# Second-attention probabilities scaled on VectorE in the later images, one full-width transfer for each first-layer weight, and new instruction orders, in an eight-core vision-transformer kernel

### What is the reference?

```python
h = tokens(x) + pos_embed                       # 197 tokens of 192 numbers for each image
# attention 1: 8 heads of 96, with a bias by distance
q, k, v = [einsum('bse,hed->bhsd', layernorm(h), w) for w in (w_q, w_k, w_v)]
attn = softmax(q @ k.T * d ** -0.5 + pos_bias(rel_emb))
h = h + einsum('bhsd,hde->bse', attn @ v, w_o)
# attention 2: 12 heads of 64; q and k are normalised per head, heads are gated
qkv = layernorm(h) @ qkv_w + qkv_b
attn = softmax(layernorm(q) * scale @ layernorm(k).T)
h = h + (gates * (attn @ v)) @ proj_w + proj_b
```

### What was edited?

`scale` of the second attention goes to VectorE for images 3 to 7 (60 heads, of which 12 were there before); GpSimd keeps the rest. Where the engine changes between one head and the next, `scale` waits for the head before. Each first-layer weight comes in one transfer of 128 partitions x 1152 numbers (the 64 lower rows folded into two halves side by side), and not in one of 128 and one of 64 partitions; `rel_emb` comes in one transfer of 112 partitions, not in three. `w1_high` and `w1_low` write the lower part in two halves. All five lists are new; of each its beginning is shown, and of VectorE's the end too.

```diff
 PE_WORK = """
-tok:0.0 tok:1.0 x1t:0.0 warm_up2:0.0 turn_rel:0.0 tok:2.0 tok:3.0 x1t:1.0 x1t:2.0 warm_up3:0.0 x1t:3.0 v1:0.0
-score:a0.2 score:a0.3 qk1:0.8 qk1:0.9 turn_p:a0.0 score:a0.4 tok:4.0 qk1:0.10 qk1:0.11 score:a0.5 mix:a0.0
-turn_p:a0.1 tok:5.0 score:a0.6 score:a0.7 turn_p:a0.2 mix:a0.1 turn_p:a0.3 tok:6.0 score:a1.0 turn_p:a0.4
-score:a1.1 turn_p:a0.5 v1:1.0 mix:a0.2 mix:a0.3 turn_p:a0.6 score:a1.2 mix:a0.4 mix:a0.5 score:a1.3 turn_p:a0.7
...
+tok:0.0 tok:1.0 x1t:0.0 warm_up2:0.0 turn_rel:0.0 tok:2.0 tok:3.0 x1t:1.0 x1t:2.0 x1t:3.0 warm_up3:0.0 v1:0.0
+score:a0.2 score:a0.3 qk1:0.8 qk1:0.9 score:a0.4 turn_p:a0.0 tok:4.0 score:a0.5 qk1:0.10 qk1:0.11 turn_p:a0.1
+mix:a0.0 tok:5.0 score:a0.6 score:a0.7 turn_p:a0.2 mix:a0.1 turn_p:a0.3 tok:6.0 score:a1.0 turn_p:a0.4
+score:a1.1 turn_p:a0.5 mix:a0.2 mix:a0.3 turn_p:a0.6 mix:a0.4 score:a1.2 mix:a0.5 score:a1.3 turn_p:a0.7 v1:1.0
...
 ACT_WORK = """
 split_hi1:0.0 w1_high:0.0 split_hi1:1.0 w1_high:0.1 split_hi1:2.0 split_hi1:3.0 w1_high:0.2 v_copy:0.0
 v_copy:0.1 qk_copy:0.0 qk_copy:0.1 qk_copy:0.2 qk_copy:0.3 qk_copy:0.4 qk_copy:0.5 exps:a0.0 qk_copy:0.6
-qk_copy:0.7 exps:a0.1 qk_copy:0.8 pt_copy:a0.0 qk_copy:0.9 exps:a0.2 w2_high:0.0 qk_copy:0.10 qk_copy:0.11
-exps:a0.3 pt_copy:a0.1 w2_high:0.1 exps:a0.4 exps:a0.5 ctx_copy:a0.0 ctx_copy:a0.1 pt_copy:a0.2 exps:a0.6
-w2_high:0.2 pt_copy:a0.3 pt_copy:a0.4 exps:a0.7 exps:a1.0 ctx_copy:a0.2 pt_copy:a0.5 ctx_copy:a0.3 exps:a1.1
...
+qk_copy:0.7 exps:a0.1 qk_copy:0.8 qk_copy:0.9 exps:a0.2 pt_copy:a0.0 w2_high:0.0 exps:a0.3 qk_copy:0.10
+qk_copy:0.11 pt_copy:a0.1 w2_high:0.1 exps:a0.4 exps:a0.5 ctx_copy:a0.0 ctx_copy:a0.1 pt_copy:a0.2 exps:a0.6
+w2_high:0.2 pt_copy:a0.3 pt_copy:a0.4 exps:a0.7 pt_copy:a0.5 ctx_copy:a0.2 ctx_copy:a0.3 exps:a1.0 exps:a1.1
...
 DVE_WORK = """
-positions:0.0 new_h:0.0 normalise1:0.0 new_h:1.0 sum_distances:0.0 split_lo1:0.0 sum_distances:0.1
-normalise1:1.0 extend_distances:0.0 w1_low:0.0 new_h:2.0 new_h:3.0 split_lo1:1.0 normalise1:2.0 normalise1:3.0
-w1_low:0.1 split_lo1:2.0 split_lo1:3.0 v_copy:0.0 w1_low:0.2 v_copy:0.1 head_means:0.0 maxes:a0.0 maxes:a0.1
-maxes:a0.2 recip:a0.0 recip:a0.1 scale_affine:0.0 maxes:a0.3 head_means:0.1 recip:a0.2 new_h:4.0 maxes:a0.4
...
+positions:0.0 new_h:0.0 normalise1:0.0 new_h:1.0 split_lo1:0.0 sum_distances:0.0 sum_distances:0.1
+normalise1:1.0 w1_low:0.0 extend_distances:0.0 new_h:2.0 new_h:3.0 split_lo1:1.0 normalise1:2.0 normalise1:3.0
+w1_low:0.1 split_lo1:2.0 scale_affine:0.0 split_lo1:3.0 v_copy:0.0 w1_low:0.2 v_copy:0.1 head_means:0.0
+maxes:a0.0 maxes:a0.1 maxes:a0.2 recip:a0.0 head_means:0.1 maxes:a0.3 recip:a0.1 recip:a0.2 maxes:a0.4 new_h:4.0
...
+maxes:f7.0 maxes:f7.1 scale:f6.11 gate_logits:7.0 gates_select:7.0 maxes:f7.2 maxes:f7.3 gates_scale:7.0
+recip:f7.0 recip:f7.1 scale:f7.0 scale:f7.1 maxes:f7.4 maxes:f7.5 recip:f7.2 recip:f7.3 scale:f7.2 scale:f7.3
+recip:f7.4 recip:f7.5 scale:f7.4 maxes:f7.6 maxes:f7.7 scale:f7.5 recip:f7.6 scale:f7.6 output:9.0 recip:f7.7
+maxes:f7.8 maxes:f7.9 scale:f7.7 recip:f7.8 scale:f7.8 output:10.0 recip:f7.9 maxes:f7.10 maxes:f7.11 scale:f7.9
+recip:f7.10 scale:f7.10 recip:f7.11 scale:f7.11 output:11.0 output:12.0
 POOL_WORK = """
-rsqrt1:0.0 rsqrt1:1.0 rsqrt1:2.0 rsqrt1:3.0 centre:0.0 centre:0.1 scale:a0.0 scale:a0.1 scale:a0.2 centre:0.2
-scale:a1.0 scale:a1.1 scale:a1.2 rsqrt2:0.0 scale:a1.3 scale:a1.4 rsqrt1:6.0 scale:a1.5 scale:a1.6 scale:a1.7
-bias_h1:0.0 bias_h1:1.0 rsqrt2:1.0 rsqrt2:2.0 rsqrt_qk:0.0 rsqrt_qk:0.1 scale:a2.0 bias_h1:2.0 scale:a2.1
...
+rsqrt1:0.0 rsqrt1:1.0 rsqrt1:2.0 rsqrt1:3.0 centre:0.0 centre:0.1 scale:a0.0 centre:0.2 scale:a0.1 scale:a0.2
+scale:a1.0 scale:a1.1 scale:a1.2 rsqrt2:0.0 scale:a1.3 rsqrt1:6.0 scale:a1.4 scale:a1.5 scale:a1.6 scale:a1.7
+rsqrt_qk:0.0 bias_h1:0.0 bias_h1:1.0 rsqrt2:1.0 rsqrt2:2.0 rsqrt_qk:0.1 scale:a2.0 bias_h1:2.0 scale:a2.1
...
 SP_WORK = """
-first_pos:0.0 load_x:0.0 first_tok:0.0 store_positions:0.0 load_x:1.0 first_rel:0.0 load_x:2.0 first_wv:0.0
-move_h:0.0 load_x:3.0 move_h:1.0 load_positions:2.0 load_positions:3.0 first_wq:0.0 first_wk:0.0
-write_distances:0.0 load_w2:0.0 read_distances:0.0 load_w2:0.1 load_wo:0.0 load_x:4.0 load_biases:0.0 load_x:5.0
-load_positions:4.0 load_positions:5.0 move_h:2.0 load_x:6.0 move_h:3.0 move_bias:0.0 load_positions:6.0
...
+first_pos:0.0 first_tok:0.0 load_x:0.0 store_positions:0.0 load_x:1.0 first_rel:0.0 first_wv:0.0 load_x:2.0
+load_x:3.0 load_positions:3.0 load_positions:2.0 move_h:1.0 move_h:0.0 first_wq:0.0 move_h:2.0 load_biases:0.0
+first_wk:0.0 write_distances:0.0 load_w2:0.0 read_distances:0.0 load_w2:0.1 load_x:4.0 load_positions:5.0
+load_positions:4.0 load_x:5.0 load_wo:0.0 move_h:3.0 load_x:6.0 move_bias:0.0 load_positions:6.0 load_x:8.0
...
-SCALED_LATE = IMAGES * (AH + FH) - 12
+SCALED_BY_DVE = 3
 WARM_UP = (20, 6, 16, 10)
 KEEP_WARM = 4
 W1_ORDER = [2, 0, 1]
 FIRST_W1 = ["first_wv", "first_wq", "first_wk"]
 
-STAGED_AT = [slice(n * AH * AD, (n + 1) * AH * AD) for n in (2, 3, 0)]
-REL_AT = slice(AH * AD, 2 * AH * AD)
+W1_STAGED = AH * AD + AH * AD // 2
 W2_ORDER = [1, 0]
 BIAS_ROW, ONES_ROW = 64, 96
 W2_ROWS = (128, BIAS_ROW + 1)
 W2_HALF = [slice(0, W2_W // 2), slice(W2_W // 2, W2_W)]
-REL_1 = 2 * MAX_DIST - 1 - 128
-REL_PARTS = [(0, 0, 128), (1, 0, 64), (1, 64, REL_1)]
+REL_ROWS = (112, 2 * MAX_DIST - 1 - 112)
 
 
 SKEWED = 16
@@ -610,10 +608,10 @@
 
 
         stage_a = qk2[:, 0:2, :].rearrange("p t e -> p (t e)")
-        stage_c = values[:, 0:4 * V_W]
+        stage1 = [qk2[:, :, :].rearrange("p t e -> p (t e)")[:, n * W1_STAGED:(n + 1) * W1_STAGED] for n in range(3)]
         stage2 = (stage_a[:, 0:W2_W], late[:, 0:W2_W])
         setup_mean = h1b[2][:, 0:2 * 2 * FH].rearrange("p (n h) -> p n h", n=2)
-        rel_rows = [st[:, REL_AT].rearrange("p (h d) -> p h d", h=AH) for st in (stage_a, stage_c)]
+        rel_rows = [values[:, n * AH * AD:(n + 1) * AH * AD].rearrange("p (h d) -> p h d", h=AH) for n in range(2)]
         rel_sum = h1b[3][:, 0:2 * AH].rearrange("p (n h) -> p n h", n=2)
         rel_rep = h1b[3][:, 64:64 + 2 * COPIED * AH].rearrange("p (n c h) -> p n c h", n=2, c=COPIED)
         ext = probt[0][0:COPIED * AH, :, :].rearrange("p t k -> p (t k)")[:, 0:ext_w]
@@ -700,10 +698,14 @@
             if value > 0:
                 eng.wait_ge(sem_, value)
 
+        def by_dve(head):
+
+            return not head.att and head.img >= SCALED_BY_DVE
+
         def scale(eng, n):
 
             eng.wait_ge(s_rec, n + 1)
-            if n >= SCALED_LATE:
+            if n > 0 and by_dve(HEADS[n]) != by_dve(HEADS[n - 1]):
                 eng.wait_ge(s_prob, n)
             pr = prob[n % 4][:, :, 0:SEQ]
             eng.tensor_tensor(pr, pr, rec[n % 4][:, :].unsqueeze(2).to_broadcast([ROWS, TILES, SEQ]),
@@ -717,12 +719,17 @@
             eng.tensor_tensor(w2[2 * i + 1][rows, cols], stage2[i][rows, cols], w2[2 * i][rows, cols].bitcast(F32),
                               ALU.subtract).then_inc(s_w2lo[i], 1)
 
+        def w1_half(k, half):
+
+            at = (2 * k + half) * (AH // 2) * AD
+            return slice(at, at + AH // 2 * AD)
+
         def w1_pairs(k, tile, staged):
 
             if k == 2:
                 return [(tile, staged)]
-            chunks = tile.rearrange("e (g c r) -> e g c r", g=GROUPS, c=IN_GROUP)
-            heads = staged.rearrange("e (g h d) -> e g h d", g=GROUPS, h=IN_GROUP + 1)
+            chunks = tile.rearrange("e (g c r) -> e g c r", c=IN_GROUP, r=AD + THIRD)
+            heads = staged.rearrange("e (g h d) -> e g h d", h=IN_GROUP + 1, d=AD)
             return [(chunks[:, :, :, 0:AD], heads[:, :, 0:IN_GROUP, :]),
                     (chunks[:, :, :, AD:], heads[:, :, IN_GROUP, :].rearrange("e g (c r) -> e g c r", c=IN_GROUP))]
 
@@ -823,15 +830,11 @@
 
             def load_rel():
 
-                for i, a, b in REL_PARTS:
-                    sp.dma_start(rel_rows[i][a:b, :, :].rearrange("r h d -> r (h d)"),
-                                 rel_emb[128 * i + a:128 * i + b, :]).then_inc(s_rel, 16)
+                sp.dma_start(values[0:REL_ROWS[0], 0:2 * AH * AD], rel_emb).then_inc(s_rel, 16)
 
             def load_w1(n):
 
-                k, w = ((2, w_v), (0, w_q), (1, w_k))[n]
-                for dst, a, b in ((stage_a, 0, 128), (stage_c, 128, DIM)):
-                    sp.dma_start(dst[0:b - a, STAGED_AT[k]], w[a:b, :]).then_inc(s_stage1[n], 16)
+                sp.dma_start(stage1[n], (w_v, w_q, w_k)[n]).then_inc(s_stage1[n], 16)
 
             def load_w2(i, a, b):
 
@@ -981,11 +984,9 @@
 
                 pe.wait_ge(s_rel_sum, 2)
                 m = COPIED * AH
-                nc.tensor.transpose(bank_s[0][0:m, 0:128], rel_rep[:, 0, :, :].rearrange("p c h -> p (c h)"),
-                                    ident[:, 0:128]).then_inc(s_rel_t, 1)
-                nc.tensor.transpose(bank_s[1][0:m, 0:REL_1],
-                                    rel_rep[0:REL_1, 1, :, :].rearrange("p c h -> p (c h)"),
```

(109 more changed lines are left out.)

333 lines of the change are left out of this document (146 added, 187 removed).

### What did one profiled run look like?

How to read it: one execution, slowest core, us unless ns; L and a number is a source line. 1 busy time by engine, 2 the same in 40 slices (tenths; PEclk the granted TensorE clock), 3 DMA queues, 4 the chain that set the end, 5 groups by cost and what they waited for, 6 DMA issues and landing times.

```text
span 510.3 us, 11356 instructions; the slowest of 8 cores (505.0 to 510.3 us)
## 1 busy us (share of the span) xinstructions
PE 498.2 (98%) x3511; PEld 442.4 (87%) x3511; DVE 344.3 (67%) x1220; ACT 392.8 (77%) x1320; POOL 228.7 (45%) x243
## 2 busy tenths in 40 slices
PE   7979999999999999999999999999999999999997
PEld 7869999989998998999898988898988888787786
DVE  1683577577876767566866867636578667878883
ACT  1259997678977796778978887798878798768884
POOL 6003854254736633164455634353544735656300
PEclk9889999999999999999999999999999999999999
DMA  7877120302001213011001020110010200210200
GB/s 193 218 162 231 50 76 10 126 0 90 20 25 52 89 48 96 4 36 47 9 9 39 32 65 11 37 51 1 23 40 7 82 10 0 75 34 0 76 15 20
DMA packets 15904, 28.18 MB, mean 55 GB/s; under 512 B 1928, under 2 KB 9675, under 8 KB 15652
## 3 DMA queue, kind: packets, MB, share of 16 engines
q1 hardware_dynamic: 15845, 27.46, 18.0%
HBM read 19.59 MB, written 7.85 MB: 54 GB/s over the span
## 4 chain that ended last, share of the span: by engine, by line
PE 91%; ACT 2%; DMA 2%; DVE 2%; issue 1%; POOL 1%; SPq 0%; DVEq 0%; ACTq 0%
PE bank_q L1015 19%; PE bank_t L1161 11%; PE bank_c L1183 9%; PE bank_q L1090 9%; PE bank_s L1139 8%; PE bank_s L1150 8%; PE bank_c L1195 6%; PE bank_q L994 5%; PE bank_q L1109 5%; PE bank_q L1103 5%; PE bank_q L1026 4%; PE bank_s L976 1%; DMA xrun<-in_x 1%; PE bank_q L1001 1%; ACT prob L1308 1%
## 5 line engine op out<-in xcount | busy, mean ns | idle before, releaser
L709 POOL TENSOR_TENSOR prob<-prob,by_row 99x394 f32<-99x394 f32 x148 | 130.5, 887 | 186.0 <-DVE by_row L1663 101.7
L1308 ACT ACTIVATE prob<-bank_s,by_row 99x197 f32<-99x197 f32 x192 | 79.4, 429 | 16.1 <-DVE by_row L1649 14.7
L1318 ACT ACTIVATE probt<-bank_t 99x396 f32<-99x396 f32 x160 | 76.4, 505 | 18.0 <-PE bank_t L1161 14.4
L1161 PEld LDWEIGHTS bank_t<-ident,prob 99*99 99x99 f32 x640 | 71.5, 166 | 10.6 <-issue 5.8
L1161 PE MATMUL bank_t<-ident,prob 99*99 99x99 f32 x640 | 78.9, 254 | 0.7 <-ACT probt L1318 0.4
L1649 DVE TENSOR_REDUCE by_row<-bank_s 99x2 f32<-99x394 f32 x96 | 51.4, 564 | 22.5 <-PE bank_s L1150 22.2
L1782 POOL TENSOR_TENSOR ss<-ss,eps_pow 128x12 f32<-128x12 f32 (+2 forms) x26 | 58.9, 2272 | 11.4 <-DVE ss L1559 11.1
L1641 DVE CUSTOM_DVE_ANT_0 prob<-bank_s,dist 99x197 f32<-99x197 f32 x128 | 41.1, 361 | 32.1 <-PE bank_s L1139 21.7
L1308 ACT ACTIVATE prob<-prob,by_row 99x197 f32<-99x197 f32 x128 | 57.3, 454 | 2.1 <-DVE by_row L1641 1.7
L1183 PE MATMUL bank_c<-probt,values 99*96 99x197 f32 (+1 forms) x256 | 50.4, 331 | 0.7 <-ACT ctx L1337 0.7
L1296 ACT ACTIVATE turned_qk<-bank_q,aff 128x197 f32<-128x197 f32 x96 | 44.2, 519 | 7.4 <-PE bank_q L1103 5.6
(11 more groups left out here) (145 smaller groups left out, 1098.4 us busy)
## 6 DMA issues: line engine op xcount, KB each, us to landing
xrun<-in_x SPq DMA_DIRECT2D x13, 384.0 KB, 4.4
...
```

What stands on the lines that cost most here:

```text
L709: eng.tensor_tensor(pr, pr, rec[n % 4][:, :].unsqueeze(2).to_broadcast([ROWS, TILES, SEQ]), ALU.mult).then_inc(s_prob, 1)
L1161: ins = nc.tensor.transpose(bank_t[n % BANKS_T][0:ROWS, kt_ * COLS + r * ROWS:kt_ * COLS + (r + 1) * ROWS], prob[n % 4][:, r, TILE_AT[kt_] ...
L1308: ins = nc.scalar.activation(prob[n % 4][:, r, 0:SEQ], a, ACT.Exp, bias=negmax[n % 4][:, r:r + 1], scale=-1.0 if head.att else 1.0, accum_ ...
L1318: nc.scalar.activation(probt[n % PROBTS][:, :, :].rearrange("p a n -> p (a n)"), bank_t[n % BANKS_T][0:ROWS, 0:2 * COLS], ACT.Copy).then_i ...
```

### How long did it take before?

| | before |
|---|---|
| time, median of 3 (range) | 510.64 us (509.94 to 510.83) |
| profiled execution, its own time | 512.11 us |
| span of the slowest core in it (of the 8) | 510.3 us (505.0 to 510.3) |
| TensorE busy, whole span | 498.2 us (98%) |
| TensorE busy in 0 to 50 us / 50 to 450 / 450 to 510.3 | 42.9 / 399.0 / 56.2 us |
| VectorE / ScalarE / GpSimd busy | 344.3 / 392.8 / 228.7 us |
| mean granted TensorE clock, 10 to 20 / 20 to 30 / 30 to 40 us / from 50 us | 0.83 / 0.90 / 0.93 / 1.00 |

### What happened to the run time?

New time over old: 1.0161, so slower.

| | before | changed |
|---|---|---|
| time, median (range) | 510.29 us (509.80 to 510.83) | 518.56 us (518.32 to 519.91) |
| span of the slowest core in the profile (of the 8) | 510.3 us (505.0 to 510.3) | 517.0 us (511.0 to 517.0) |
| VectorE / ScalarE / GpSimd busy | 344.3 / 392.8 / 228.7 us | 361.4 / 395.4 / 186.4 us |

The changed kernel is slower: 1.0161 times the kernel before, 95% interval 1.0142 to 1.0179, which is 8.3 us. The profiled executions, 512.11 and 518.76 us, lie 6.7 us apart, as do their spans. In four executions further down one die ran at a lower granted clock (576 to 592 us); the ratios leave them out, and without them the medians 510.45, 514.33 and 511.0 would be 510.37, 514.22 and 510.94.

The account below looks back on a forecast made before the run. TensorE, busy 498.2 of 510.3 us, was taken to bound the kernel. The sum was 510.6 - 1.5 (start) - 1.5 (scalings) = 507.6 us, range 503.0 to 512.0.

Parts of the forecast that it names:

- The new order starts the chain at the start earlier; about 1.5 us gained.: First 50 us: x1t ahead of 3.69 us of warm-up starts ScalarE's chain about 2 us earlier; net about 1.5 us gained.
- fewer transfers should help the weights land, which I count as nothing: At the start: fewer weight transfers should help the weights land; counted as nothing in the sum.
- the way to the other side: VectorE's scalings hold back maxima and bank copies from image 3 on, third weight lands late: 512.5 us; slower given 0.20.
- Four more instructions cost some 0.4 us a weight.: At the start: the halves add four ScalarE instructions to the third weight's high part, costing some 0.4 us.
- 0.27 us less for each head's chain, 1.5 us gained.: Later: 48 more heads scaled by VectorE at 570 ns, not 843; 2.9 us of weight-load waits, 1.5 us gained.
- VectorE's load grows to 372 us, which has room.: Whole kernel: 48 more scalings add 27.4 us to VectorE, to 372 of 510 us, which has room.

### Why was the prediction wrong?

The prediction said 507.6 us, the likeliest case a gain; 518.56 us was measured, 8.3 us above the kernel before. **The main cause is the new instruction orders.** One misplaced transfer at the start costs 4.3 us: with w_k alone moved ahead in the transfer list the kernel took 514.26 us. The last part of the lists accounts for most of the remaining 3.7: with the old order put back for all that starts behind 360 us (scalings on GpSimd again, w_k ahead) it took 511.40 us, against 511.0 for the kernel before.

1. *The new order starts the chain at the start earlier; about 1.5 us gained.* This step failed twice. The last x1t (the transposed tokens of the first layer) did come out ahead of the warm-up: ScalarE split it at 27.8 us and not at 32.4. But ScalarE's next item needs the third weight, and "fewer transfers should help the weights land, which I count as nothing" did not look at what stands ahead of it in the new transfer list. There w_k stands behind the store of a token tile that waits for VectorE, and it was issued at 24.7 us and not at 20.0. ScalarE waited for it for 5.06 us on the slowest core. The prediction named a late third weight as part of the way to the other side and priced that side at 512.5 us in all. This part of it alone cost 4.3 us. The second failure is the gain itself. It was taken from ScalarE's wait of 1.94 us, but in the kernel before TensorE had hardly waited for ScalarE: its fourth v1 product (a product with w_v), the one that needs the first copy of v, started at 36.01 us, 0.1 us after the end of the third:

```profile
35.58 0.34 PE L1015 MATMUL bank_q<-w_hi_a,xh 128*98 128x384 f32 x1
36.01 0.42 PE L1015 MATMUL bank_q<-w_lo_a,xh 128*98 128x384 f32 x1
```

From the first v1 product to the first scores TensorE took 8.8 to 9.3 us in the kernel before and 8.8 to 9.0 with w_k moved ahead, and in the latter it was 0.3 us behind at 43 us. So of the 1.5 us nothing could be seen once the weight was in time.

2. *Four more instructions cost some 0.4 us a weight.* Right in kind, a little low: 2.49 us for the eight, 1.89 for the four, so 0.6. The wide transfers in the old lists, with these instructions, made the kernel 0.34% slower (512.62 us, ratio 1.0034), so "which I count as nothing" did not hold for them. The 0.8 us seen at the start fits those instructions; another 0.8 us that appears later in that run isn't explained.

3. *0.27 us less for each head's chain, 1.5 us gained.* This failed. The durations were right (843 ns on GpSimd, 560 on VectorE), but the gain was read off waits that bounded nothing. With only the 48 scalings moved to VectorE in the old lists, each right behind its reciprocal, the kernel took 516.40 us, 5.8 us more than the kernel before: the move alone lost where 1.5 us of gain stood in the sum. With 48 scalings cut to 2 of 197 columns, on GpSimd as before, the old lists took 510.45 us against 510.22, so even without that work there was nothing to gain. TensorE itself was idle for only 1.7 to 2.7 us behind 300 us in the kernel before, for all causes together; the 2.9 us are waits of weight loads, which overlap matmuls.

4. *VectorE's load grows to 372 us, which has room.* For the changed kernel the conclusion held, and the size was off: 361.4 us. The same cut in the new lists took 19 us from VectorE and returned nothing (514.33 us, and 514.26 with the full work). The way to the other side named VectorE's scalings as what would hold TensorE up. The changed kernel's trace seems to say so too, since VectorE is busy for 27.3 of the 30 us from 450 to 480 us, and for 24.5 before. But with the scalings moved back to GpSimd the kernel took 520.50 us, so in the new lists that theory fell. In the old lists it is what happened: with the scalings alone moved, TensorE was idle for 5.4 to 6.7 us behind 300 us and not for 1.7 to 2.7, and 2.1 to 2.6 us of that ended with an operation of VectorE. How much of the 5.8 us is the work and how much its place in the list stays open.

5. *What the sum left out.* The five new lists were given no term past the first 50 us. They cost the rest, and no single wait shows it. The sum of matmul spacings beyond their usual, from 300 us to the end, is 54.5 us before and 57.5 after, by my count from both traces. It is made of many waits, most of 0.3 to 0.6 us, the longest 1.5. The one that grew most behind 370 us is the wait of TensorE's weight loads for ScalarE's copies of the turned probabilities (us in total, times, longest), before and after:

```profile
PEld bank_c L1195 <- ACT probt L1318: 0.8, 3, 0.3
```

```profile
PEld bank_c L1196 <- ACT probt L1323: 2.0, 3, 1.5
```

One place where the new lists are late shows on the slowest core's chain. The last image's v comes back from memory, and its gates are computed, at 486 us; VectorE stands idle for it for 1.4 us and holds back the maxima behind it:

```profile
477.16 4.44 DMA v_flow<-v2s
...
481.94 4.41 DMA values<-v_flow
...
486.37 0.17 DVE gmax L1585
```

This spot can't be the whole: only two of the eight cores waited more than 0.4 us there, and the median core came to it 6.4 us later than in the kernel before, when it was 5.7 us behind already. The two joined lists show only that the loss comes with the order behind 360 us; the scalings changed engine with it, and which items cost the time stays open. With the new order put behind 360 us of the old one the kernel took 516.68 us (ratio 1.0102); the old lists with the same wide transfers took 512.62 (1.0034). By either difference, 3.5 to 4.1 us, the last part costs at least the 2.7 us that the trace put there.
